# Eight runs of repeated identity transposes are removed from TensorE's program

**Trace summary.** One profiled execution on the slowest core, in us unless ns is written; L12 is line 12 of the kernel. 1 busy time (PEld: TensorE's weight loads), 2 busy tenths in 40 slices (PEclk: granted clock), 3 DMA queues, 4 the chain that ended last, 5 costly groups with the idle time before them and its releaser, 6 DMA issues.

```text
span 842.5 us, 17143 instructions
## 1 busy us (share of the span) xinstructions
PE 775.2 (92%) x4685; PEld 697.3 (83%) x4694; DVE 437.4 (52%) x931; ACT 304.4 (36%) x592; POOL 520.5 (62%) x377
## 2 busy tenths in 40 slices
PE   4678799989698889999999999999999999999994
PEld 3665687876576789999999999999999999999993
DVE  5989697878777344334333333433343343333434
ACT  1467346477341223322233333223333322323330
POOL 1332677486676888340788554485884387888480
PEclk9897999999899999999999999999999999999998
DMA  8476249992233446252466445256556256999898
GB/s 296 133 275 240 80 144 342 406 358 100 70 128 126 162 139 195 98 182 86 143 192 184 127 157 180 86 179 191 179 179 179 77 188 140 221 220 219 192 211 289
DMA packets 68348, 153.56 MB, mean 182 GB/s; under 512 B 6721, under 2 KB 8769, under 8 KB 68321
## 3 DMA queue, kind: packets, MB, share of 16 engines
q0 software_dynamic: 23888, 70.86, 30.9%
q1 hardware_dynamic: 43280, 80.26, 28.0%
q10 hardware_dynamic: 1152, 2.10, 0.7%
HBM read 85.43 MB, written 67.76 MB: 182 GB/s over the span
## 4 chain that ended last, share of the span: by engine, by line
PE 73%; DVE 14%; POOL 5%; ACT 2%; issue 2%; DMA 2%; SPq 0%; DVEq 0%; ACTq 0%
PE bank L764 38%; PE bank L781 21%; PE bank L1230 4%; POOL dispatched L598 4%; PE bank L772 3%; PE bank L896 2%; DVE onehot L1856 1%; PE bank L789 1%; PE bank L919 1%; PE bank L946 1%; DVE amax L1737 1%; DVE row_max L1784 1%; DVE xa L1781 1%; DMA wa<-in_fside_BxS2xS_dram 1%; POOL wa L581 1%
## 5 line engine op out<-in xcount | busy, mean ns | idle before, releaser
L764 PE MATMUL bank<-ring,xr_hi 128*128 x1264 | 262.5, 330 | 1.6 <-DVE xr_lo L2185 1.6
L764 PEld LDWEIGHTS bank<-ring,xr_hi 128*128 128x128 f32 x1264 | 211.3, 189 | 8.8 <-issue 2.1
L781 PE MATMUL bank<-ring,ht_hi 112*128 (+1 forms) x570 | 181.1, 399 | 4.0 <-ACT spare L1397 2.7
L764 PE MATMUL bank<-ring,xr_lo 128*128 x632 | 153.2, 323 | 0.0
L538 POOL CAST ring<-raw 128x1408 fp32r<-128x1408 f32 x34 | 46.2, 1359 | 138.4 <-PE bank L764 119.4
L1286 ACT ACTIVATE ht_hi<-bank 128x384 fp32r<-128x384 f32 x95 | 46.6, 491 | 227.8 <-PE bank L772 223.8
L781 PEld LDWEIGHTS bank<-ring,ht_hi 112*128 112x128 f32 x570 | 104.4, 189 | 22.8 <-issue 5.2
L2194 DVE TENSOR_TENSOR ht_lo<-bank,ht_hi 128x384 fp32r<-128x384 f32 x79 | 44.1, 558 | 146.6 <-ACT ht_hi L1286 146.6
L781 PE MATMUL bank<-ring,ht_lo 112*128 (+3 forms) x285 | 112.5, 395 | 0.0
L540 POOL TENSOR_TENSOR ring<-raw,ring 128x1408 fp32r<-128x1408 f32 x34 | 110.5, 3249 | 2.8
L2210 DVE TENSOR_SCALAR y_out<-bank,tile_weight 128x512 f32<-128x512 f32 x79 | 59.3, 751 | 100.8 <-PE bank L781 100.8
(11 more groups left out here) (239 smaller groups left out, 1105.2 us busy)
## 6 DMA issues: line engine op xcount, KB each, us to landing
raw<-in_L_ffn_w_routed_dram POOLq DMA_DIRECT2D x32, 704.0 KB, 5.8
x_in<-dispatched SPq DMA_DIRECT2D x79, 264.0 KB, 2.8
expert_out<-zero_rows SPq DMA_DIRECT2D x9, 2304.0 KB, 16.0
expert_out<-y_out SPq DMA_DIRECT2D x79, 256.0 KB, 2.0
raw<-in_L_ffn_w_routed_dram POOLq DMA_DIRECT2D x16, 448.0 KB, 4.2
dispatched<-zero_rows SPq DMA_DIRECT2D x1, 4224.0 KB, 19.6
acc<-in_x_dram SPq DMA_DIRECT2D x4, 1024.0 KB, 11.5
raw<-in_L_ffn_w_routed_dram POOLq DMA_DIRECT2D x16, 256.0 KB, 4.1
```

Of the source, the lines that this page charges most:

```text
L764: last = mm(outs[m], half[:, c * P:(c + 1) * P], ring13(w, slot_at, c, m), start=(c == 0 and half is x_hi and w == HI13), stop=(c == KC - ...
L781: last = mm(into[:, :], half[0:size, c * P:(c + 1) * P], ring2(w, slot_at, c), start=(n == 0), stop=(n == 8))
```

**Old kernel.**

| what | value |
|---|---|
| time, median of 3 runs (lowest to highest) | 844.62 us (841.41 to 844.73) |
| profiled execution: its time, its span | 844.07 us, 842.5 us |
| mean granted clock of TensorE | 0.975 |
| TensorE matmuls, busy | 775.2 us (92%) |
| TensorE weight loads, busy | 697.3 us (83%) |
| VectorE, busy | 437.4 us (52%) |
| ScalarE, busy | 304.4 us (36%) |
| GpSimd, busy | 520.5 us (62%) |

**Task.**

```python
def _smooth_quant_linear(x, w):
    amax_x = jnp.max(jnp.abs(x), axis=0)
    amax_w = jnp.max(jnp.abs(w), axis=0)
    s = jnp.sqrt(jnp.maximum(amax_x, EPS) / jnp.maximum(amax_w, EPS))
    xs, ws = x / s, w * s
    x_scale = jnp.maximum(jnp.max(jnp.abs(xs), axis=-1, keepdims=True), EPS) / QMAX
    w_scale = jnp.maximum(jnp.max(jnp.abs(ws), axis=-1, keepdims=True), EPS) / QMAX
    x_q = jnp.clip(jnp.round(xs / x_scale), -QMAX, QMAX)
    w_q = jnp.clip(jnp.round(ws / w_scale), -QMAX, QMAX)
    return x_q @ w_q.T * x_scale * w_scale.T
...
    # first part: gate and up, silu(gate) * up, down
    x = x + jnp.tanh(g_xattn[0]) * _L0_xattn_ref(_layernorm(x, axis=-1), fside_BxS2xS2_0, ctx_1024)
    # second part, with xn = _layernorm(x)
    scores = jax.nn.sigmoid(jnp.einsum('ed,btd->bte', gate_w, xn)) + gate_b
    weights, indices = jax.lax.top_k(scores, TOP_K)
    shared_out = jax.nn.silu(xn @ w1_shared) * (xn @ w3_shared) @ w2_shared
    # expert e of a token: silu((xn @ w1[e]) * (xn @ w3[e])) @ w2[e], weighted
    x = x + jnp.tanh(g_ffn[0]) * (shared_out + routed_out)
```

**Change tried.** The helper `stay_busy` and its eight calls are removed. Together they issue 209 transposes of the 128x128 identity (40, 20, 24, 16, 26, 40, 28 and 15). Every wait stays where it was.

```diff
-            def stay_busy(into, times):
-
-                for _ in range(times):
-                    transpose(into[:, 0:P], ident[:, :], ident[:, :])
-
             def c1(t, half):
 
                 b, r = t // ROWS, t % ROWS
                 if half == 0:
-                    if t == 0:
-                        stay_busy(bank[5], 40)
-                    elif t == 1:
-                        stay_busy(bank[7], 20)
...
                 if c >= 2:
-                    if (b, L, c) == (2, 1, 2):
-                        stay_busy(bank[7], 24)
                     pe.wait_ge(s[f"w_max{L}"], LINEARS[L] * b + c - 1)
...
                 if c == 0:
-                    if (b, L) == (0, 1):
-                        stay_busy(bank[7], 16)
                     pe.wait_ge(s["xn_ready" if L == 1 else "a_ready"], ROWS * b + ROWS)
...
             def spread_s(b, L):
-                if (b, L) == (1, 2):
-                    stay_busy(bank[7], 26)
                 pe.wait_ge(s[f"smooth{L}"], b + 1)
...
                 if n == 0:
                     pe.wait_ge(s[f"s_copied{L}"], b + 1)
-                    if b == 0:
-                        stay_busy(bank_of(b, L, 0), (40, 28)[L - 1])
                 pe.wait_ge(s[scaled], ROWS * b + r + 1)
...
                         pe.wait_ge(s["a_ready"], ROWS + 2)
-                if b == 0 and r == 0:
-                    stay_busy(bank[7], 15)
                 pe.wait_ge(s["xn2_ready"], ROWS * b + r + 1)
```

**After the run.** The edit cost 0.68% of the run time.

| what | before | after |
|---|---|---|
| median of 20 runs (lowest to highest) | 843.71 us (841.41 to 844.98) | 848.28 us (845.61 to 853.45) |
| ratio of after to before | | 1.0068 (95% interval 1.0056 to 1.0080) |
| profiled execution: its time, its span | 844.07 us, 842.5 us | 849.07 us, 847.5 us |
| mean granted clock | 0.975 | 0.957 |
| TensorE matmuls, busy | 775.2 us | 763.7 us |

The account below looks back on a forecast made before the run. It took the kernel to be bound by a chain of waits across engines ahead of 240 us and by busy TensorE behind. Gain 5.3 us less clock cost 2.3 made 3 us faster: 841.6 us, range 836.5 to 848.

Parts of the forecast that it names:

- The two runs in the chain give 5.3 us: Runs of 15 (87.34 us, 3.36 us long) and 26 transposes (2.84 us): together 6.2 us off the path, counted as 5.3.
- The other six mostly fill time in which TensorE would wait: Remaining removed runs: TensorE still sat idle 0.93 and 0.87 us behind those of 16 and 24 transposes.
- 1 us each at 18 and 54 us: Transposes behind 18.02 and 54.50 us may run at the lower clock: up to 2.7 and 2.2 us more, counted 1 each.
- 5.3 against 2.3: Whole kernel: 5.3 us gained from two chain runs, 2.3 us lost to the lower clock; 3 us faster.
- Nothing of the 600 us behind 240 us changes but its start: Behind 240 us TensorE is busy nearly all the time; all eight removed runs lie between 15 and 116 us.
- The strongest way to slower: Clock low from 87 to 116 us, router's and shared expert's first products take twice their time; with early losses, 850 us.
- The router's products at 95 us, priced at 0.3 us: Router's products, counted at 0.3 us more within the clock's cost of 2.3 us.

**Why the prediction was wrong: two runs priced as idle filling were worth more than the two in the chain.**

The prediction was 3 us faster (841.6 us, range 836.5 to 848), reckoned from 844.62 us, the median of three runs, where that of twenty is 843.71; the kernel became 5.7 us slower by the ratio, 848.28 us, just outside the range.

**The main cause.** The kernel became slower because the removed transposes had kept TensorE's clock up. Where they are gone, TensorE stands still ahead of short groups of real work, the granted clock falls from 1.00 to 0.50, and that real work, which is in the chain of waits, takes up to twice its time. With the four runs ahead of 60 us (16, 40, 24 and 28 transposes) alone taken out the kernel is 0.41% slower (3.4 us), 2.4 us of it visible in its trace by 88 us: eight transposes at 18 us take 1.72 us instead of 1.09, four at 56 us take 1.12 instead of 0.66. With the 40 and 20 transposes ahead of the shared expert's first products alone taken out it is 0.37% slower (3.1 us): TensorE stands 4.98 us, the clock falls to 0.50, and twelve products take 3.9 us instead of 1.9. With 36 transposes put back into just that idle time, and the products left where they had moved to, the loss is gone (ratio 1.0000). For this second place the clock is therefore shown to be the cause; for the early four it is shown that their removal costs 3.4 us, and that it does so by the clock rests on the longer durations in the traces.

The Trainium skill, "TensorE: Matmul & The Clock Gate", Part 1, states that the throttled clock is the default and activity lifts it, between the two levels of 1.2 and 2.4 GHz; the clock of 0.50 behind 4.98 us of idle time, and 1.00 with 36 transposes in it, agree. Part 4 of the same page of the Trainium skill states that the full clock does not engage for TensorE's transpose mode. For the transposes against the identity in this kernel the traces show otherwise, and the measurement decides: where 40 of them were all of TensorE's work from 110 to 115 us the clock was 1.00 and stayed there.

**"The two runs in the chain give 5.3 us."** They stood in the chain, as said, and on TensorE the number is right: with them alone taken out the spread of the smoothing factors behind them starts 5.25 us earlier, counted from GpSimd's first cast. But a second chain ran beside it. With the runs of 15 and 26 alone taken out the kernel gained only 0.09% (0.8 us, with an interval that reaches zero). GpSimd had waited 1.90 us for the smoothing factors whose spread the run of 26 held up; without that run it starts as soon as its own previous work is done, and from its cast of the weights to this point 1.96 us less are needed, not 5.3. The row with the wait (GpSimd idle 1.90 us at 102.05 us) was in the trace of before; the step that failed is that a run's whole length was taken for a gain without asking which engine comes second.

**"The other six mostly fill time in which TensorE would wait", so that they cost nothing to lose but at 18 and 54 us.** This misses by about as much. That the time is idle without them is right; that is what lets the clock fall. The prediction counted 1 us each at 18 and 54 us and nothing for the runs of 40 and 20 near 103 and 114 us. That nothing is the step that failed here: the low clock, priced for the early places, was not priced for these two, and they are worth 3.1 us by the measured time; 1.4 us of it is seen in the trace between the first and the fourth scatter (13.30 us against 11.89). For the early stage 2 us stood against 3.4 measured (interval 2.4 to 4.5). The two places priced were read well: in the trace after the change 0.96 us is lost from 18 to 23 us and 0.88 from 55 to 65 us; left out were 0.6 us from 23 to 50 us. These add up to 2.4 us against the one trace of before at 65 us; that trace is a late one (five traces with the same instructions up to GpSimd's first cast reach it at 85.63 to 88.33 us, and it at 88.12), and against the mean of the five the two kernels without the early runs are 3.1 us late there. So the three parts, each measured alone, sum to 0.8 gained against 3.4 and 3.1 lost, 5.7 us slower, where the prediction had 5.3 against 2.3. That this is the measured size to the tenth is in part luck, as what stays open shows.

**"Nothing of the 600 us behind 240 us changes but its start."** That TensorE is busy nearly all the time there holds only behind 302 us: in the trace of before it was busy for 34.2 of the 42 us from 260 to 302 us, at a mean clock of 0.92, and there the kernels do differ, as told below.

**"The strongest way to slower."** It named the low clock but put it from 87 to 116 us. The router's products at 95 us, priced at 0.3 us, and the shared expert's first products ran at the full clock without the runs (the clock was 1.00 from 95 to 110 us). Low were the eight transposes ahead of them at 89 us (1.97 us instead of 1.04) and the stretch from 110 to 120 us, behind the early first products, not in them (0.79 and 0.53).

**What stays open.** The parts do not add up to the same sum by every path: with the four late runs out together the kernel was only 0.05% slower, 0.4 us, where their two halves alone say 2.3 us, and 0.46% for both groups of four leaves 1.9 us of the whole unexplained. Both differences are a little larger than the intervals explain (their half-widths, combined as the root of the sum of squares, give about 1.6 and 1.7 us), so the sizes of the parts are known to 1 to 2 us and no better. In the one profiled execution of the changed kernel 3.8 us of the 5.0 us arise behind 268 us, where nothing was removed: one scatter took 2.15 us instead of 1.07, the first products of the tile loop ran at the lower clock until about 307 us instead of 302, and from the last group of products it took 14.2 us to the end instead of 12.9. Up to the first scatter of the last batch (268 us), counted from GpSimd's first cast, the changed kernel and the one with only the four late runs out stand alike, 0.9 and 0.6 us ahead of before; only behind that do they part, to 2.9 and 0.3 us behind at the end. Long scatters of 1.8 to 2.1 us also show in four of the six experiments, in slower and in not slower ones; from that scatter to the last products those four take 562.7 to 563.0 us, the kernels without one 561.9 to 562.0, and the changed kernel 564.5. Whether such things come more often because of the change was not settled. The runs of the changed kernel do spread over 7.8 us (845.61 to 853.45), those of before over 3.6 (841.41 to 844.98).

**What to carry to other kernels.**

Work whose result nobody reads can be worth its time if it keeps TensorE's clock up in front of short work that is in the chain: look at the granted clock of the stretches behind each idle time before you call a filler free to remove. What a run takes out of the chain was worth no more here than the wait of the engine behind it, which stands in that engine's row (GpSimd idle for 1.90 us, where TensorE came 5.25 us earlier). A filler is best wholly in idle time: with 36 transposes there the kernel lost nothing, while one of 62 that reached over the end of the idle time brought at most 1.95 us by the clock and let the real work begin 1.57 us later, and the time was the same. And one trace of each kernel is little: the same instructions reached the same point at times 2.7 us apart.

**What the runs showed of the hardware.**

- At the lower clock eight transposes of 128x128 f32 took 1.9 us and at the upper 1.1; four products of 128x352 took 1.54 and 0.91 us.
- An idle time of about 2.5 us ahead of 32 us was followed by the lower clock in the trace of before. In another execution, with the same instructions up to there, the clock was low at 23 us, the filler behind it began 1.35 us later, only 0.91 us of idle time remained and the clock was 1.00 from 30 to 40 us, which put the kernel 2.5 us ahead at 88 us. A single execution's early clock can so hide or feign an effect of this size.
- Where VectorE and GpSimd meet, VectorE's total delay hardly depended on when it came: from the start of GpSimd's block to the first scatter it was 16.2 to 16.4 us in eight traces, though the long instruction was the comparison in three of them (5.9 us) and the weighting in the other five (4.6 to 4.7 us). The Trainium skill, "SBUF — State Buffer", section "SBUF: two separate sides", states that a VectorE operation with two inputs in SBUF and a GpSimd operation that reads SBUF exclude each other for a whole instruction. That VectorE is held agrees; how long differs from trace to trace. The comparison took 1.07 us beside GpSimd's multiplications (1.2 to 1.3 us each) in one, and in another 5.92 us, in which several of them and a cast went by.
